# New order of work for the first and last graphs of a fused GNN and attention kernel, with the last graph's attention split in two halves

**Trace summary.** One profiled execution on the slowest core, in us unless ns is written; L12 is line 12 of the kernel. 1 busy time (PEld: TensorE's weight loads), 2 busy tenths in 40 slices (PEclk: granted clock), 3 DMA queues, 4 the chain that ended last, 5 costly groups with the idle time before them and its releaser, 6 DMA issues.

```text
span 458.6 us, 6515 instructions
## 1 busy us (share of the span) xinstructions
PE 407.2 (89%) x1770; PEld 305.6 (67%) x1770; DVE 377.2 (82%) x831; ACT 359.8 (78%) x710; POOL 222.0 (48%) x249
## 2 busy tenths in 40 slices
PE   3779989999999999999999999999999999684360
PEld 1557767777878777787878787878787878461120
DVE  3427698999999999999999999999999989774501
ACT  4326568798989899898989898989898988865532
POOL 3031323455657482929292938465565735342422
PEclk9969999999999999999999999999999999895757
DMA  5612333342435152616161525334340404030000
GB/s 223 229 46 94 137 130 123 118 135 116 162 104 172 54 200 57 219 46 229 47 209 56 180 86 150 127 123 155 115 162 0 138 2 137 0 139 20 4 23 23
DMA packets 14147, 51.47 MB, mean 112 GB/s; under 512 B 1696, under 2 KB 1696, under 8 KB 10016
## 3 DMA queue, kind: packets, MB, share of 16 engines
q1 hardware_dynamic: 13824, 50.34, 32.2%
q10 hardware_dynamic: 288, 0.73, 0.4%
HBM read 46.86 MB, written 4.19 MB: 111 GB/s over the span
## 4 chain that ended last, share of the span: by engine, by line
PE 85%; ACT 5%; DVE 4%; POOL 2%; issue 1%; DMA 1%; ACTq 0%; POOLq 0%; DVEq 0%
PE p_agg L379 20%; PE p_gat L472 14%; PE p_r L348 5%; PE p_r L349 5%; PE p_r L350 5%; PE p_z L350 5%; PE p_z L348 5%; PE p_nat L436 5%; PE p_z L349 5%; PE p_gat L480 3%; PE p_hn L350 2%; PE p_hn L349 2%; PE p_hn L348 2%; PE p_in L348 2%; PE p_in L349 2%; PE p_in L350 2%
## 5 line engine op out<-in xcount | busy, mean ns | idle before, releaser
L297 POOL TENSOR_TENSOR x_div<-x,inv_sum 128x512 f32<-128x512 f32 x16 | 17.6, 1098 | 140.1 <-DVE inv_sum L834 140.1
L379 PE MATMUL p_agg<-edge,nat_lo 128*128 128x512 f32 x192 | 78.9, 411 | 3.5 <-ACT nat_hi L602 2.2
L472 PE MATMUL p_gat<-prob,x_div 128*128 128x512 f32 x128 | 64.2, 649 | 15.2 <-POOL x_div L297 15.2
L379 PE MATMUL p_agg<-edge,nat_hi 128*128 128x512 f32 x192 | 77.2, 402 | 0.0
L320 POOL TENSOR_TENSOR hT_lo<-hT,hT_hi 128x512 fp32r<-128x512 f32 x32 | 41.0, 1281 | 40.9 <-ACT hT_hi L597 40.9
L472 PEld LDWEIGHTS p_gat<-prob,x_div 128*128 128x128 f32 x128 | 26.5, 210 | 44.1 <-issue 26.8
L828 DVE CUSTOM_DVE_ANT_0 prob<-prob,off 128x512 f32<-128x512 f32 x64 | 51.2, 802 | 0.7 <-ACT prob L628 0.7
L287 POOL TENSOR_TENSOR prod<-y,wa_mid 128x1024 f32<-128x1024 f32 x16 | 38.3, 2392 | 23.5 <-DVE y L786 23.5
L569 ACT ACTIVATE agg_hi<-p_agg 128x512 fp32r<-128x512 f32 x48 | 28.8, 600 | 22.7 <-PE p_agg L379 20.9
L634 ACT ACTIVATE prob<-prob,neg_max 128x512 f32<-128x512 f32 x64 | 46.1, 724 | 0.0
L379 PEld LDWEIGHTS p_agg<-edge,nat_lo 128*128 128x128 f32 x192 | 37.1, 193 | 13.3 <-ACT nat_hi L602 3.0
(11 more groups left out here) (105 smaller groups left out, 1123.6 us busy)
## 6 DMA issues: line engine op xcount, KB each, us to landing
adj_in<-in_adj SPq DMA_DIRECT2D x16, 1024.0 KB, 4.7
adjT_in<-in_adjT SPq DMA_DIRECT2D x16, 1024.0 KB, 5.5
hT<-in_xT SPq DMA_DIRECT2D x16, 256.0 KB, 2.6
x_nat<-in_x SPq DMA_DIRECT2D x16, 256.0 KB, 2.7
x_res<-in_x SPq DMA_DIRECT2D x16, 256.0 KB, 2.6
out<-out_nat SPq DMA_DIRECT2D x16, 256.0 KB, 5.7
w_all<-in_weights ACTq DMA_DIRECT2D x1, 704.0 KB, 4.9
cols<-in_cols ACTq DMA_DIRECT2D x1, 4.0 KB, 6.1
```

Source lines behind the costliest of these rows:

```text
L379: last = nc.tensor.matmul(p_agg[:, :], part[g % RING][:, s * D:(s + 1) * D], edge[g % RING][:, s, :], start=(s == 0 and part is nat_lo), s ...
L472: last = nc.tensor.matmul(p_gat[:, :], g.x1_div[:, j, :], g.prob[:, j, :], start=(j == 0), stop=(j == NT - 1))
```

**Starting point.**

| what | value |
|---|---|
| time before, median of 3 runs | 459.49 us (458.45 to 460.79) |
| the profiled execution's own time | 460.46 us |
| its span | 458.6 us |
| mean granted TensorE clock | 0.952 |
| TensorE matmuls busy | 407.2 us, 89% of the span |
| VectorE, ScalarE, GpSimd busy | 377.2, 359.8, 222.0 us |
| DMA | 51.47 MB, mean 112 GB/s |

**Reference program.**

```python
# x: (16, 512, 128) f32, adj: (16, 512, 512) int32, about 1.6% ones
A = (adj != 0)
h = x
for i in range(3):
    m = h @ weight[i]                             # (b, n, 128)
    aggr = einsum('bst,bsd->btd', A, m)
    gi, gh = aggr @ w_ih.T + b_ih, h @ w_hh.T + b_hh
    r, z = sigmoid(i_r + h_r), sigmoid(i_z + h_z)
    n = tanh(i_n + r * h_n)
    h = (1 - z) * n + z * h
x = layernorm(x + h)

hw = x @ W
s1, s2 = hw @ a[:128], hw @ a[128:]
e = leaky_relu(s1[:, :, None] + s2[:, None, :], 0.2)
att = softmax(where(adj > 0, e, NEG_BIG), axis=1)
x = layernorm(x + elu(att @ hw))
```

**Change tried.** The two ends of the program are written out by hand; the loop is kept for turns 4 (5 on ScalarE, 6 on the loads) to 12 or 14.

- Start: the first adjacency matrix is loaded and turned into edges in four slices, and the first aggregation takes them one by one. The weights come in three transfers in place of one. Graph 1 runs its layers beside those of graph 0 from the beginning.
- End: unit (15, 0) goes ahead of (14, 1); the three layers of graphs 14 and 15 alternate. `turn_h3(15)` stands ahead of `times_w(13)`, `attend(14)` and everything behind it. Parts of the attention of graphs 11 to 13 stand later.
- The last graph: its score products and their sums are made by VectorE (`sum_last_dots`, eight fused multiply-and-sum instructions on 128x128), its scores are spread into the bank p_hn, its x1 is divided by VectorE. `attend_half` and `times_w_half` do the attention in two halves of 256 columns through four banks (p_hn, p_z, p_r, p_agg), and every step behind them, to the store, is done in halves; the second half is normalized on VectorE.
- The residual input has two buffers. Banks, waits and places in the counters follow the new order. What is computed is the same.

```diff
-    UNITS = [(t - k, k) for t in range(B + LAYERS - 1) for k in (2, 1, 0) if 0 <= t - k < B]
+    UNITS = [(0, 0), (1, 0), (0, 1), (1, 1), (0, 2), (2, 0)]
+    UNITS += [(t - k, k) for t in range(3, B - 1) for k in (2, 1, 0)]
+    UNITS += [(B - 3, 2), (B - 1, 0), (B - 2, 1), (B - 1, 1), (B - 2, 2), (B - 1, 2)]
...
+    TURNS = [(0, 0), (1, 0), (0, 1), (1, 1), (0, 2), (2, 0), (2, 1), (1, 2), (3, 0)]
+    TURNS += [turn for t in range(4, 14) for turn in ((t - 1, 1), (t - 2, 2), (t, 0))]
+    TURNS += [(13, 1), (12, 2), (14, 0), (13, 2), (15, 0), (14, 1), (15, 1), (14, 2), (15, 2)]
+    TURN_PLACE = {unit: i for i, unit in enumerate(TURNS)}
...
+        ATT_BANK, W_BANK = [p_hn, p_r], [p_z, p_agg]
+        HALF = NT // 2
+        FOLD_BANK = [p_gat, p_nat, p_gat]
...
+        def gat_bank(b):
+            return p_hn if b == B - 1 else p_gat
...
+            def store_half(h):
+                if h == 0:
+                    sp.wait_ge(first_half_out, 1)
+                else:
+                    sp.wait_ge(second_half_out, 1)
+                tiles = slice(h * HALF, (h + 1) * HALF)
+                sp.dma_start(out[B - 1][:, tiles, :], attention(B - 1).out_nat[:, tiles, :]).then_inc(last_stored, 16)
+
+            def load_first_adj(s):
+                sp.dma_start(adj_in[:, s, :], adj[0][:, s, :]).then_inc(first_adj_in[s], 16)
...
+            load_first_adj(0)
+            load_first_adj(1)
+            load_first_adj(2)
             load_xT(0)
-            load_x(0)
-            load_adj(0)
-            for t in range(B + LAG + 3):
+            load_first_adj(3)
...
+            def aggregate_first(s):
+                if s == 0:
+                    pe.wait_ge(x_hi_made, 1)
+                    pe.wait_ge(x_lo_made, 1)
+                pe.wait_ge(first_edge_made, s + 1)
+                for part in (nat_lo, nat_hi):
+                    last = nc.tensor.matmul(p_agg[:, :], part[0][:, s * P:(s + 1) * P], edge[0][:, s, :],
+                                            start=(s == 0 and part is nat_lo), stop=(s == NT - 1 and part is nat_hi))
+                if s == NT - 1:
+                    last.then_inc(agg_done, 1)
 
...
+            def attend_half(h):
+                g = attention(B - 1)
+                pe.wait_ge(last_div_made, 1)
+                pe.wait_ge(exp_done, NT * B)
+                rows = slice(h * HALF * P, (h + 1) * HALF * P)
+                for j in range(NT):
+                    last = nc.tensor.matmul(ATT_BANK[h][:, 0:HALF * P], g.x1_div[:, j, :], g.prob[:, j, rows],
+                                            start=(j == 0), stop=(j == NT - 1))
+                last.then_inc(att_half, 1)
+
+            def times_w_half(h):
+                pe.wait_ge(yT_half, h + 1)
+                for s in range(HALF):
+                    tile = slice((h * HALF + s) * P, (h * HALF + s + 1) * P)
+                    last = nc.tensor.matmul(W_BANK[h][:, s * D:(s + 1) * D], attention(B - 1).yT[:, tile],
+                                            w_all[:, GW:GW + D], start=True, stop=True)
+                last.then_inc(gat_half, 1)
+
...
-            for t in range(B + LAG + 3):
...
-            for t in range(B + LAG + 3):
+            fold_weights(0)
+            fold_weights(1)
+            aggregate_first(0)
+            fold_weights(2)
+            aggregate_first(1)
+            aggregate_first(2)
+            aggregate_first(3)
+            hidden_r(0, 0)
+            hidden_n(0, 0)
+            message_r(0, 0)
+            message_n(0, 0)
+            hidden_z(0, 0)
+            hidden_n(1, 0)
+            message_z(0, 0)
+            hidden_r(1, 0)
+            aggregate(1, 0)
+            hidden_z(1, 0)
+            turn_h(0, 0)
+            fold_a()
+            message_r(1, 0)
+            message_z(1, 0)
+            message_n(1, 0)
+            aggregate(0, 1)
+            hidden_r(0, 1)
+            hidden_z(0, 1)
+            hidden_n(0, 1)
+            turn_h(1, 0)
+            message_r(0, 1)
+            message_z(0, 1)
+            message_n(0, 1)
+            aggregate(1, 1)
+            hidden_r(1, 1)
...
+            message_n(14, 2)
+            message_z(14, 2)
+            aggregate(15, 2)
+            hidden_n(15, 2)
+            hidden_r(15, 2)
+            message_r(15, 2)
+            hidden_z(15, 2)
+            message_n(15, 2)
+            turn_h3(14)
+            message_z(15, 2)
+            attend(13)
+            turn_h3(15)
+            times_w(13)
+            spread_s1(14)
+            spread_s1(15)
+            attend(14)
+            times_w(14)
+            attend_half(0)
+            times_w_half(0)
+            attend_half(1)
+            times_w_half(1)
 
         @block.scalar
...
-            act.dma_start(w_all[:, :], weights).then_inc(w_in, 16)
+            act.dma_start(w_all[:, WHH:GWT], weights[:, WHH:GWT]).then_inc(whh_in, 16)
+            act.dma_start(w_all[:, W0:WHH], weights[:, W0:WHH]).then_inc(w_in, 16)
             act.dma_start(cols[:, :], cols_in).then_inc(cols_loaded, 16)
+            act.dma_start(w_all[:, GWT:GW + D], weights[:, GWT:GW + D]).then_inc(gw_in, 16)
...
+            def keep_yT_half(h):
+                act.wait_ge(att_half, h + 1)
+                rows = slice(h * HALF * P, (h + 1) * HALF * P)
+                nc.scalar.activation(attention(B - 1).yT[:, rows], ATT_BANK[h][:, 0:HALF * P], ACT.Identity)\
+                    .then_inc(yT_half, 1)
+
+            def elu_min_half(h):
+                act.wait_ge(gat_half, h + 1)
+                tiles = slice(h * HALF, (h + 1) * HALF)
+                nc.scalar.activation(attention(B - 1).elu[:, tiles, :], as_nat(W_BANK[h][:, :])[:, 0:HALF, :], ACT.Relu,
+                                     scale=-1.0).then_inc(q_half, 1)
+
+            def elu_exponent_half(h):
+                act.wait_ge(q_half, h + 1)
+                elu = attention(B - 1).elu[:, h * HALF:(h + 1) * HALF, :]
+                nc.scalar.activation(elu, elu, ACT.Exp, scale=-1.0).then_inc(elu_exp_half, 1)
+
+            def normalize_half(h):
+                g = attention(B - 1)
+                act.wait_ge(stored[(B - 1) % 2], 16 * ((B - 1) // 2))
+                act.wait_ge(y2_half, h + 1)
+                act.wait_ge(rstd_half, h + 1)
+                act.wait_ge(shift_half, h + 1)
+                for s in range(h * HALF, (h + 1) * HALF):
+                    last = nc.scalar.activation(g.out_nat[:, s, :], g.y2[:, s, :], ACT.Identity,
+                                                bias=g.shift[:, 1, s:s + 1], scale=g.rstd[:, 1, s:s + 1])
+                last.then_inc(first_half_out, 1)
+
...
+            gate_n(15, 2)
+            normalize_out(11)
+            keep_yT(13)
+            elu_min(13)
+            elu_exponent(13)
+            normalize_x1(14)
+            leaky(14, 0)
+            leaky(14, 1)
+            leaky(14, 2)
+            leaky(14, 3)
+            exp_tile(14, 0)
+            exp_tile(14, 1)
+            exp_tile(14, 2)
+            exp_tile(14, 3)
+            normalize_x1(15)
+            leaky(15, 0)
+            leaky(15, 1)
+            leaky(15, 2)
+            leaky(15, 3)
+            exp_tile(15, 0)
+            exp_tile(15, 1)
+            keep_yT(14)
+            exp_tile(15, 2)
+            exp_tile(15, 3)
+            elu_min(14)
+            elu_exponent(14)
+            normalize_out(12)
+            keep_yT_half(0)
+            normalize_out(13)
+            elu_min_half(0)
+            elu_exponent_half(0)
+            keep_yT_half(1)
+            elu_min_half(1)
+            elu_exponent_half(1)
+            normalize_out(14)
+            normalize_half(0)
 
         @block.vector
         def _(dve):
...
+            def sum_last_dots():
+                g = attention(B - 1)
+                dve.wait_ge(y1_made, B)
+                for w in range(2):
+                    for s in range(NT):
+                        last = nc.vector.tensor_tensor_reduce(g.prod[:, w, s, :], g.y1[:, s, :], wa_mid[:, w, :], 1.0,
+                                                              0.0, ALU.mult, ALU.add, g.dots[:, w, s:s + 1])
+                last.then_inc(dots_made, 1)
+
+            def divide_last_x1():
+                g = attention(B - 1)
+                dve.wait_ge(inv_made, B)
+                dve.wait_ge(x1_made, B)
+                nc.vector.tensor_tensor(g.x1_div[:, :, :], g.x1[:, :, :],
+                                        g.inv_sum[:, :].rearrange("p (s o) -> p s o", o=1).broadcast_to([P, NT, D]),
+                                        ALU.mult).then_inc(last_div_made, 1)
+
...
+            def normalize_half(h):
+                g = attention(B - 1)
+                dve.wait_ge(stored[(B - 1) % 2], 16 * ((B - 1) // 2))
+                dve.wait_ge(rstd_half, h + 1)
+                for s in range(h * HALF, (h + 1) * HALF):
+                    last = nc.vector.tensor_scalar(g.out_nat[:, s, :], g.y2[:, s, :], g.mv[:, 1, s, 0:1],
```

(248 more changed lines are left out.)

945 lines of the change are left out of this document (681 added, 264 removed).

**Outcome.** The kernel now needs 5.7% less time.

The changed kernel takes 432.6 us (median of four, 432.42 to 433.93) beside 458.97 us before on the same chip: a ratio of 0.9427, 95% interval 0.9391 to 0.9464, or 26.4 us less. The forecast was 441 us, 18 us less, within 432 to 449 us; the result lies 0.6 us inside the lower end of that range.

What follows compares the result with a forecast made beforehand. TensorE was taken to bound the kernel between the ends, so only the ends could gain: 459.5 less 5 (start), 4 (last units) and 9 (tail) gives about 441 us, range 432 to 449.

Steps and rivals of the forecast that it cites:

- The bound: In the middle loop TensorE has no idle time, 180.00 us busy of 180, and passes on what the start gains.
- The start: First aggregation 3 to 4 us earlier by sliced edges and smaller weights transfer; with graph 1 beside graph 0, 5 us.
- The last units: Alternating graphs 14 and 15 and putting attention off brings the closing of the last recurrent unit 4 us forward.
- The tail: From the closing of the last recurrent unit to the end: about 36 us in place of 45, 9 less.
- The halves: Last attention in two halves, about 3.3 us each at low clock; 15 to 16 us from division to the end.
- The score products: In the tail, the score products of graph 15, 2.35 us on GpSimd, leave the path.
- The rival: At both ends new fixed orders make engines wait on each other, TensorE longer at low clock: 463 us; slower 0.03.

**Why the kernel became 26 us faster, and where the prediction of 441 us was right and wrong.**

The kernel went from 459.0 to 432.6 us because waiting on TensorE's dependent steps at both ends was filled with other graphs' work. No work was removed: the busy time of ScalarE is 358.2 us after and 359.8 before. TensorE's fell from 407.2 to 400.2 us, with a mean granted clock (the clock that TensorE got, as a share of 2.4 GHz) of 0.983 in place of 0.952. Read at the closing of the same recurrent unit (one layer of one graph) in both traces, 10.9 us are gained before graph 4, nothing in the loop, 7.0 us in the last units and 10.2 us from the last unit to the end. The forecast of 18 us less counted 5, 4 and 9 for these three parts; every sign was right and every part was taken too small, the start by more than half. So the forecast was right in its direction and its range, but the 441 us were 8 us too high.

**The bound (right).** The prediction said that the loop in the middle is bound by TensorE and passes on what the start gains. The units from the first layer of graph 3 to the last of graph 12 close 10.9 us earlier throughout, and with the new start alone the kernel took 448.8 us, 10.3 less than before.

**The start (right in sign, its size half and its reason wrong).** The prediction counted 5 us, mostly for earlier loads: the first aggregation 3 to 4 us sooner because the edges come in slices and the first weights in a smaller transfer. That is the step that failed. The aggregation began at 10.64 us in place of 11.19, because the smaller transfer of weights was awaited until 7.7 us and the single large one until 5.7. With the order of the first turns put back and the new loads kept, the kernel took 442.7 us, and the first layer of graph 4 closed at 112.0 us, as before (112.1). With the loads put back and the order kept, it took 431.5 us, no slower. So order is the main cause: graph 1's first unit stands in the stretch in which TensorE had waited 4.93 us for graph 0's new state and 1.46 us for its transposed copy. TensorE's idle time in the first 100 us falls by 7.1 us, from 16.4 to 9.4 (100 less 83.56 and 90.65 of busy time). The rest is the rate of the matmuls. Behind those waits the granted clock was 0.50, the 1.2 GHz level, until about 32 us, and the eight matmuls of an aggregation took 3.75 us there and 1.84 after the change. That took about 2.7 us by the records of that stretch (eleven matmuls at 0.43 in place of 0.23 us, four transposes in 1.1 in place of 0.6). And the first aggregation of all took 3.75 us before and 2.43 after, 1.3 less. The three together make 11.1 us, where 10.9 were measured. The Trainium skill describes the same pattern as the second part, idle stretches between bursts of matmuls that send the array back to half rate, in "TensorE: Matmul & The Clock Gate", section "HAM oscillation — how this bites in real kernels"; the trace agrees, with 0.50 behind the wait of 4.93 us and 1.00 where the wait is gone.

The loads did gain 1.2 us in the loop, seen against the kernel with the loads put back, and lost them again in the last units. There one masking instruction of VectorE took 2.81 us in place of 0.68, beside a GpSimd product that had started 0.15 us before it, and TensorE waited 1.92 us. With the loads put back VectorE came first, and the wait was gone. That is read from the traces, where all six kernels with the new end fit it; no run tested it.

**The last units (right in sign, small).** The prediction gave 4 us for letting graphs 14 and 15 alternate and putting attention off; it measured 7.0. Taken over the same stretch, from 350 us before and 339.1 us after to the closing of the last unit, TensorE's idle time falls from 6.7 us (57.02 busy of 63.7) to 3.3 (53.42 of 56.7, of which 1.92 are the wait just told), and its busy time by 3.6 us. The 3.4 us less of idle time are what the prediction had in mind: before, TensorE waited 4.14 us for the state of graph 15 behind its second layer. The 3.6 us are mostly work that was put behind the last unit: TensorE made 24 matmuls of the attention in this stretch before and 20 after (11.8 and 9.1 us), and one product with W and one spreading of scores fewer. The attention of graph 13 stood ahead of the last aggregation and now stands, at 394.21 us, in the time in which TensorE would wait for the last state; behind it the wait is 0.40 us. This is read from the two traces; no run took the parts one by one.

**The tail (right, as a sum).** The prediction said 9 us, for y1 of graph 15 (its state plus the residual, with which its attention begins) being there before it is needed; it measured 10.2 (34.7 us in place of 44.9; it said about 36). With the transpose of graph 15 put back behind the attention of graph 14, and with it what hangs on it, the kernel took 445.1 us, 12.5 more. So without this one place in TensorE's order nothing is gained in the tail: it was then 47.5 us long (442.8 less 395.3), longer than before. That the put-off work, such as the elu of graph 13, is what else the tail now carries is argued from the order of work; no run measured it.

Divided at the division of graph 15's x1, the tail gained 3.3 us ahead of it (24.3 before, 21.0 after; the prediction expected about 20) and 6.9 behind it (20.6 and 13.6; it expected 15 to 16). Behind it, 2.9 us are the attention itself, 3.75 us in two halves in place of 6.66, because TensorE no longer stands idle ahead of it. Idle time of TensorE ahead of the last attention, before and after:

```profile
439.14 6.64 PE L472 MATMUL p_gat<-prob,x_div 128*128 128x512 f32 x8 [6.92 <-POOL x_div L297]
```

```profile
417.60 1.99 PE L658 MATMUL p_hn<-prob,x_div 128*128 128x256 f32 x8 [1.18 <-DVE x_div L1454]
```

The granted clock was 0.56 from 439 to 446 us before, and 0.97 and 1.00 from 412 to 424 us after. Bringing graph 15 next to graph 14 filled the gap, and with it came the full clock.

**The halves (right in sign, their price at TensorE wrong).** The prediction took 15 to 16 us from the division to the store and 3.3 us for each half at low clock. They took 2.01 and 1.74 us at nearly full clock; from the division at 416.86 to the end it is 13.6 us. With the last attention in one piece the kernel took 436.0 us, so the halves are worth 3 us, all of it in the steps behind the matmuls: 3.71 us of attention in one piece are as many as the two halves together.

**The score products (wrong).** The prediction let 2.35 us of GpSimd's time leave the path. With the products back on GpSimd the kernel took 433.1 us, no measurable difference: the eight fused instructions on VectorE leave 4.6 us from the residual to the moments, the one on GpSimd with its reduction 4.7. No run put back the division of the last x1, which went from GpSimd (1.05 us) to VectorE (0.70).

**The rival (did not come).** It said that the fixed orders would make engines wait on each other, up to 463 us, a number that no row gives. No new wait of the written-out orders at the ends cost more than 4.0 us on TensorE, that for the scores of graph 15, and this one lies beside ScalarE's work, which is the bound in that stretch: 5.76 of the 6 us from 400 to 406. The wait of 1.92 us in the last units is of the kind that the rival had in mind.

**What to carry to other kernels.**

Where a steady loop saturates an engine, what the profile offers lies in the filling and the draining, and it is read per stretch: ask what the bound engine's next instruction waits for there, and whether an independent item's work could stand before it. In the drain, look for the instruction with which the last item's chain begins, and for whatever stands ahead of it in its engine's order without feeding it; here one transpose and what hangs on it were worth 12 us, while moving the score products to a faster engine was worth nothing. Cutting the first transfers finer gained 1.2 us in the loop and nothing at the end, so look for the place where a small gain is lost before calling it none. Filling a gap pays twice where the clock falls behind a gap: here about 7 us of waiting and 2.7 us of low clock at the start, and 2.9 us of low clock in the last attention. Read two traces at the same marker in the work rather than at the same time; the gain then falls apart into stretches by itself.

**What the runs showed of the hardware that was not expected.**

- The first weights came later in a smaller transfer: 384 KB, issued as the second of four on its queue, were awaited until 7.7 us, and 704 KB as the first until 5.7 us. The Trainium skill says in "DMA: Bandwidth & Descriptors", section "Issuing engines are not separate DMA queues", that transfers of all engines interleave on the same 16 DMA engines; that fits, as ten other transfers were issued in the first 4.7 us, but no run separated sharing from the order on the queue.
- The first matmuls of the kernel came at intervals of 0.43 us (the first aggregation before, 11.75 to 14.74 us), as those at a granted clock of 0.50 did, though the records give 1.00 for that stretch; the last six of the changed kernel's first aggregation took 1.58 us together.
- The same attention of graph 14 (eight matmul records) took 5.18 to 6.77 us in the executions of the changed kernel and its variants, and 3.6 us for the graphs before. When the clock comes back within it moves the end by up to 1.6 us, as much as some edits. In the changed kernel the granted clock was 0.50 from 406 to 412 us and 0.97 from 412 to 418, and the attention took 5.20 us. With the last attention in one piece it was 0.50 and 0.70, and the attention took 6.77 us, though nothing was changed ahead of it.
- Where VectorE and GpSimd instructions overlap, the later one can be held for the whole of the earlier. VectorE's masking instruction of 128x512 took 2.81 us in place of 0.68 and ended 0.55 us after GpSimd's product of 128x1024, which had started first. The other way round, a GpSimd instruction of 128x4 elements that mostly takes 0.20 us took 1.18 us while VectorE made a 128x2048 mask, and the two ended within 0.1 us of each other, at 410.4 and 410.5 us. The Trainium skill has in "SBUF — State Buffer", section "SBUF: two separate sides", that VectorE and GpSimd contend for a shared pair of ports; the trace agrees with it in these places, and no run tested it.
